# Linear attention between two half FFNs: k by token through VectorE transposes and DMA, key sums in the scores' buffer, a new order of work

## The chip, the core and the metric

The kernel runs on one core of a Trainium2 chip. A core has TensorE (PE in the rows, its weight loads PEld), VectorE (DVE), ScalarE (ACT), GpSimd (POOL) and SyncE (SP), which here only issues DMAs. Each runs its own list of instructions in order and waits on semaphores where its code says so. The metric is device time in microseconds: the median of three runs before is 2390.56 us (2390.17 to 2390.65).

## The reference, cut to what matters

```python
x = x + 0.5 * ffn(layernorm(x));  x = x + attn(layernorm(x));  x = x + 0.5 * ffn(layernorm(x))   # x: (16, 1024, 512)

def attn(x):                       # 16 heads of D = 32, causal linear attention
    q, k, v = split(x @ w_attn)    # q, k = elu(.) + 1
    S = S + k_t[:, None] * v_t[None, :];  z = z + k_t       # running state of a head
    y_t = (q_t @ S) / (sum(q_t * z) + EPS)
    return y @ w_proj

def ffn(x):                        # M = 64, INNER = 16
    s = x @ Win + bin_;  h = relu(s[..., None] * W1 + b1)
    g = sum_h(h * W2) + b2;  return g @ Wout + bout
```

All is float32. The recurrence over tokens is computed in tiles of 128 tokens. In a tile the scores k.q are masked to the causal half and multiplied with v, the state S of the tiles before is applied to q, and S then grows by k^T v of the tile. That last product contracts over tokens, so it needs k with tokens on the partitions, while the projection leaves k with channels on them.

## The kernel before

**Blocks.** The 16 x 1024 tokens are 32 blocks of 512 (`NB`), two to a sequence, each of 4 tiles (`t`) of 128. The loop `for j` has 34 steps. In step j the attention of block j, the second FFN (half 0) of block j-1 and the first FFN (half 1) of block j+2 are done side by side; below, "even" and "odd" is j. An odd block is the second of its sequence: its last tile needs no update of S (`updates`), so two blocks have 7 updates, not 8.

**Steps on TensorE** (lines of the kernel before). Projections q and k by head group g (`project`, through L993): 12 matmuls each of 128x512 in float32r, of which three make one product at near float32 accuracy. `values`: v by token, the same work in two parts of 6. `ff_in` (L1011): both FFNs' first product in two parts of 128 small matmuls. `den` (L1053): the denominators, 4 groups. `scores` (L1085): a tile's k.q of all heads, into the four banks of `att`. `attend` (L1101 and L1110): S.q and the masked scores A times v, again into `att`. `update` (L1121): k^T v. `key` (L1073): four 128x128 transposes of k through the identity. `channels` (L1036): the same for the next block's normalised input. `outer` (L993 with wp): output projection, two parts. `ff_out` (L1027).

**What answers them.** ACT and DVE split each projection into elu parts (L489, L491, L727); DVE adds k up along tokens (`zsum`, L739, into `z2`, two buffers of one group), POOL multiplies with q (L358), PE sums over channels (`den`), DVE takes the reciprocal (`rec`, L750 and L752). Then SP spreads it over the heads' channels (`spread`): 4 DMAs `scratch<-rden` (L258), a wait for their landing, a wait for the end of `ff_in` (whose input shares memory with the target, `xf1` = `rs`), 4 DMAs `xf<-scratch` (L264). DVE multiplies each tile of y with it (`ynorm`, L757), ACT and DVE split the result in high and low parts (`yh` L426, `yl` L681), and only after `yl` of tile t may `scores` of tile t+1 write the same four `att` banks. ACT copies k by token from its bank to `ktok` (L426), a single buffer. Half of each tile's score masks go through ACT and POOL (L426, L362), half through DVE (L764). The FFN's inner part is 16 pairs of ACT and DVE instructions (`hidden`, L464 and L702; the first is L699).

**What sets the order.** Each engine's order is written out by hand in its own loop. Which PSUM bank a product gets follows from `give` and `give_all`, which walk the products in PE's order; `take` on PE then waits until the bank's last user is gone. Rows of before are thus placed by four lists: PE (L1147 to L1219), DVE (L823 to L968), ACT (L550 to L651), SP (L292 to L298).

Of the kernel before, what the change touches and what calls it, by code (L numbers as in the profile page):

```python
# [42 lines left out]
def macaron_kernel(nc, x, w_attn, w_proj, Win, bin_, W1, b1, W2, b2, Wout, bout, out):  # L43
# [10 lines left out]

    ctx = ExitStack()
    with ctx:
# [25 lines left out]
        ktok = sb("ktok", [P, C])  # L82
# [45 lines left out]
        s_pv, s_v, s_kt, s_ktok = (sem(f"s_{n}") for n in ("pv", "v", "kt", "ktok"))  # L128
# [45 lines left out]
        def emptied(kind, b, i):  # L174
# [13 lines left out]
            if kind == "key":  # L188
                return s_ktok, nth_update(b, i)
# [4 lines left out]
        def give(among, *products):  # L194

            for kind, b, i in products:
                there = on(b) and not (kind in ("o0", "o1") and (kind, b, i) in spot) and not (kind in ("up", "key") and not updates(b, i))
# [16 lines left out]
        for j in range(NB + 2):  # L214
            give(ATT + RING, ("k", j, 0), ("k", j, 1), ("q", j, 0), ("q", j, 1), ("k", j, 2), ("k", j, 3), ("q", j, 2),
                 ("den", j, 0), ("q", j, 3), ("v", j, 0), ("key", j, 0))
            if on(j - 1) or on(j + 2):
                give_all("in", j, 0)
            give(ATT + RING, ("v", j, 1))
            give_all("sc", j, 0)  # L220
            give(RING, ("v", j, 2), ("up", j, 0), ("key", j, 1), ("v", j, 3), ("xT", j + 1, 0))
            give_all("sc", j, 1)
            give(RING, ("y", j, 0), ("up", j, 1), ("key", j, 2))
            give_all("sc", j, 2)
            give(RING, ("y", j, 1), ("up", j, 2), ("xT", j + 1, 1))
            give_all("sc", j, 3)
            give(RING, ("y", j, 2))
            give(ATT + RING, ("xT", j + 1, 2), ("xT", j + 1, 3), ("y", j, 3), ("o0", j - 1, 0), ("o1", j + 2, 0),
                 ("key", j, 3), ("up", j, 3), ("o0", j - 1, 1), ("o1", j + 2, 1), ("o0", j - 1, 2), ("o1", j + 2, 2),
# [11 lines left out]
        def _(eng):  # L241
# [25 lines left out]

            load(0)
            load(1)
            eng.dma_start(z2[0:1, 1, :], bout.rearrange("(a n) -> a n", a=1)).then_inc(s_bout, 16)  # L270
# [11 lines left out]
            for h in range(2):  # L282
                eng.dma_start(z2[M * h:M * h + M, 0, :], Wout).then_inc(s_wo, 16)
# [21 lines left out]
        def _(eng):  # L305
# [35 lines left out]
            def wout_lo():  # L341
                e.wait_ge(s_woh, 1)
                eng.tensor_tensor(wo_l[:, :], z2[:, 0, :], f32(wo_h[:, :]), ALU.subtract).then_inc(s_wol, 1)
# [8 lines left out]
            def zsum(b, g):  # L352
                z = z2[:, g % 2, :]
# [29 lines left out]
            for j in range(NB + 2):  # L383
                if on(j):
                    zsum(j, 0)
                if on(j - 1):
                    bias(0, j - 1, 0)
                if on(j):
                    zsum(j, 1)
                    zsum(j, 2)  # L390
                    zsum(j, 3)
                if on(j + 2):
                    bias(1, j + 2, 0)
                    bias(1, j + 2, 1)
                    bias(1, j + 2, 2)
                if on(j):
                    mask(j, 0, 0)
                    mask(j, 0, 2)
                if on(j - 1):
                    bias(0, j - 1, 1)  # L400
# [5 lines left out]
                if on(j - 1):  # L406
                    bias(0, j - 1, 2)
                    bias(0, j - 1, 3)
                if on(j):
# [3 lines left out]
                if on(j + 3):  # L413
                    rstds(L1, j + 3)
                if on(j + 2):
                    bias(1, j + 2, 3)
# [5 lines left out]
        def _(eng):  # L422
# [80 lines left out]
            def key(b, t):  # L503
                e.wait_ge(s_kt, nth_update(b, t))

                e.wait_ge(s_up, nth_update(b, t) - 1)
# [27 lines left out]
            copy(wo_h[:, :], z2[:, 0, :], s_woh)  # L534
# [15 lines left out]
            for j in range(NB + 2):  # L550
                if on(j):
                    project(j, 1, 0)
                    project(j, 1, 1)
                    project(j, 0, 0)
                    project(j, 0, 1)
                if on(j + 2):
                    normalise(L1, j + 2, 0)
                if on(j):
                    project(j, 1, 2)
                    project(j, 1, 3)  # L560
                if on(j + 2):
                    normalise(L1, j + 2, 1)
                    normalise(L1, j + 2, 2)
                if on(j):
                    project(j, 0, 2)
                if on(j + 2):
                    normalise(L1, j + 2, 3)
                if on(j):
                    project(j, 0, 3)
                if on(j + 1):  # L570
                    normalise(L2, j + 1, 0)
                if on(j):
                    key(j, 0)
                    values(j, 0)
                if on(j - 1) or on(j + 2):
                    ff_bias(j)
                    hidden(j, 0)
                    hidden(j, 1)
                if on(j):
                    values(j, 1)  # L580
                if on(j - 1) or on(j + 2):
                    hidden(j, 2)
                if on(j):
                    score(j, 0, 0)
                    score(j, 0, 2)
                if on(j - 1) or on(j + 2):
                    hidden(j, 3)
                    hidden(j, 4)
                if on(j):
                    values(j, 2)  # L590
                if on(j - 1) or on(j + 2):
                    hidden(j, 5)
                    hidden(j, 6)
                    hidden(j, 7)
                if on(j):
                    ysplit(j, 0)
                if on(j - 1) or on(j + 2):
                    hidden(j, 8)
                if on(j):
                    key(j, 1)  # L600
# [644 lines left out]
```

## Time and profile before

| | |
|---|---|
| median of 3 runs | 2390.56 us |
| profiled execution, span | 2391.91 us, 2390.1 us |
| PE busy | 2294.7 us, 96% |
| DVE, ACT, POOL busy | 1940.2, 1426.8, 812.3 us |
| DMA issues of one block | 4 scratch<-rden, 4 xf<-scratch, a store, a load |

How to read it: the span runs from the first to the last instruction of one profiled execution. Matmuls overlap in their pipeline, so a matmul's own duration (0.40 us for 128x512) is longer than the distance between two starts (0.23 us); what a step costs TensorE is read from starts. In a timeline row the bracket is the idle time ahead of it and what ended it.

### The profile page before, as it was taken

The page shows a single profiled execution, that of the slowest core. Times are in us where ns is not written, and L with a number is a line of the kernel's source. Part 1 is how long each engine was busy: PE and PEld are TensorE (multiplying, and loading weights), DVE is VectorE, ACT ScalarE, POOL GpSimd, SP SyncE. Part 2 cuts the span into 40 slices and gives each one's busy share as a digit, 9 for nine tenths or more (in the row PEclk, how much of TensorE's full clock was granted, in tenths as well). Part 3 has the DMA queues.
Part 4 walks back from the last instruction along what each step waited for, and adds up shares of the span by engine and source line. Part 5 has one row for each costly group of instructions (what it writes and reads, how often), then busy time and mean ns, then how long its engine had stood idle before and what let it go on. Part 6 is the DMA issues. An engine that isn't in the chain of part 4 may idle for free.

```text
span 2390.1 us, 74560 instructions
## 1 busy us (share of the span) xinstructions
PE 2294.7 (96%) x32450; PEld 1763.3 (74%) x32450; DVE 1940.2 (81%) x3346; ACT 1426.8 (60%) x2267; POOL 812.3 (34%) x864
## 2 busy tenths in 40 slices
PE   3999999999999999999999999999999999999995
PEld 3777777777777777777777777777777777777773
DVE  6678888888888888888888988888988888887766
ACT  5555656555656555656655656655656655656654
POOL 5233233333333333333333333333333333333311
PEclk7999999999999999999999999999999999999997
DMA  5001102111101111111111111111111111110110
GB/s 172 20 20 37 55 20 56 55 55 37 55 20 56 55 55 38 55 34 42 55 55 40 52 38 38 55 55 44 48 38 38 56 55 49 43 38 20 37 38 36
DMA packets 49592, 111.51 MB, mean 47 GB/s; under 512 B 8177, under 2 KB 10225, under 8 KB 45170
## 3 DMA queue, kind: packets, MB, share of 16 engines
q1 hardware_dynamic: 49266, 106.74, 15.3%
q8 instruction: 256, 4.19, 0.8%
q14 instruction: 70, 0.57, 0.1%
HBM read 72.12 MB, written 34.60 MB: 45 GB/s over the span
## 4 chain that ended last, share of the span: by engine, by line
PE 74%; DVE 15%; issue 4%; POOL 4%; ACT 1%; SPq 1%; DMA 0%; DVEq 0%; POOLq 0%; ACTq 0%
PE bank L993 33%; PE att L993 13%; PE att L1011 6%; PE att L1085 5%; PE att L1110 5%; DVE st L664 3%; DVE res L714 3%; DVE acc_psum L702 2%; PE att L1101 2%; PE bank L1036 2%; PE bank L1073 2%; POOL z L358 2%; PE att L1027 2%; PE bank L1121 1%; DVE xf L692 1%
## 5 line engine op out<-in xcount | busy, mean ns | idle before, releaser
L449 ACT ACTIVATE xhat<-res,nmr,rstd 128x512 f32<-128x512 f32 x384 | 302.2, 808 | 353.8 <-DVE nmr L672 291.0
L464 ACT ACTIVATE ffr<-ffs,b1c,w1c 128x512 f32<-128x512 f32 (+1 forms) x544 | 427.9, 812 | 20.5 <-DVE acc_psum L702 13.9
L702 DVE SCALAR_TENSOR_TENSOR acc_psum<-ffr,w2c,acc_psum 128x512 f32<-128x512 f32 (+1 forms) x510 | 382.6, 750 | 48.8 <-ACT ffr L464 27.6
L362 POOL TENSOR_SCALAR_AFFINE_SELECT A<-A 128x512 f32<-128x512 f32 x256 | 157.0, 638 | 705.0 <-ACT A L426 705.0
L350 POOL TENSOR_TENSOR res<-res,hbout 128x512 f32<-128x512 f32 x256 | 352.2, 1393 | 4.0 <-ACT xhat L449 3.4
L664 DVE BATCH_NORM_STATS2 st<-res 128x6 f32<-128x512 f32 x384 | 260.7, 679 | 16.7 <-DMA res<-in_L_attn_x_dram 11.0
L358 POOL TENSOR_TENSOR z<-qT,z 128x512 f32<-128x512 f32 x128 | 165.9, 1296 | 268.6 <-DVE zc L744 118.3
L993 PE MATMUL att<-xh,wa_h 128*128 128x512 f32 x584 | 235.2, 403 | 1.9 <-DVE xl L681 1.9
L993 PE MATMUL att<-xh,wa_l 128*128 128x512 f32 x584 | 231.3, 396 | 0.0
L993 PE MATMUL att<-xl,wa_h 128*128 128x512 f32 x584 | 231.2, 396 | 0.0
L993 PE MATMUL bank<-wa_h,xh 128*128 128x512 f32 x504 | 214.7, 426 | 0.5 <-issue 0.5
L328 POOL TENSOR_SCALAR nmr<-mv 128x4 f32<-128x4 f32 x96 | 22.1, 230 | 556.4 <-DVE mv L666 556.4
L426 ACT ACTIVATE A<-att 128x512 f32<-128x512 f32 x256 | 138.5, 593 | 106.6 <-PE att L1085 106.6
L993 PE MATMUL bank<-wa_l,xh 128*128 128x512 f32 x504 | 199.1, 395 | 0.4 <-issue 0.4
L993 PE MATMUL bank<-wa_h,xl 128*128 128x512 f32 x504 | 199.0, 395 | 0.0
L692 DVE STREAM_TRANSPOSE xf<-xhat 128x512 f32<-128x512 f32 x256 | 174.7, 696 | 23.5 <-ACT xhat L449 23.4
L764 DVE TENSOR_TENSOR A<-att,tri 128x512 f32<-128x512 f32 x256 | 163.5, 680 | 19.5 <-PE att L1085 19.5
L993 PE MATMUL bank<-xh,wa_h 128*128 128x512 f32 x440 | 176.6, 401 | 0.0
L993 PE MATMUL bank<-xl,wa_h 128*128 128x512 f32 x440 | 173.8, 395 | 0.0
L993 PE MATMUL bank<-xh,wa_l 128*128 128x512 f32 x440 | 173.8, 395 | 0.0
L993 PE MATMUL bank<-wp_h,yh 128*128 128x512 f32 x388 | 172.9, 446 | 0.7 <-DVE yl L681 0.7
L1011 PE MATMUL att<-xf,win 32*64 32x128 f32 x8192 | 149.2, 276 | 20.9 <-DVE xf L692 10.1
(128 smaller groups left out, 4967.2 us busy)
## 6 DMA issues: line engine op xcount, KB each, us to landing
res<-in_L_attn_x_dram SPq DMA_DIRECT2D x32, 1024.0 KB, 5.3
xf<-scratch SPq DMA_DIRECT2D x128, 256.0 KB, 4.4
out_dram<-res SPq DMA_DIRECT2D x32, 1024.0 KB, 4.7
scratch<-rden SPq DMA_DIRECT2D x128, 8.0 KB, 1.5
kT<-in_L_attn_w_attn_dram SPq DMA_DIRECT2D x1, 1024.0 KB, 5.3
qT<-in_L_attn_w_attn_dram SPq DMA_DIRECT2D x1, 1024.0 KB, 10.9
v<-in_L_attn_w_attn_dram SPq DMA_DIRECT2D x1, 1024.0 KB, 14.2
A<-in_L_attn_w_proj_dram SPq DMA_DIRECT2D x4, 256.0 KB, 14.0
```

What stands on the lines that cost most here:

```text
L350: eng.tensor_tensor(r[:, t, :], r[:, t, :], hbout[:, :], ALU.add).then_inc(s_bias[half], 1)
L358: eng.tensor_tensor(z, qT[:, g, :], z, ALU.mult).then_inc(s_zq, 1)
L362: eng.affine_select(out=A[:, h, :, :], in_=A[:, h, :, :], compare_op=ALU.is_ge, fill=0.0, base=0, pattern=[[0, 4], [1, P]], channel_multip ...
L426: eng.activation(dst, src, ACT.Copy).then_inc(done, 1)
L449: eng.activation(xhat[t % 2][:, :], res[b % SLOTS][:, t, :], ACT.Identity, bias=nmr[:, n, b % 2, t:t + 1], scale=rstd[:, n, b % 2, t:t + 1 ...
L464: eng.activation(ffr[i % 2][p, :], ffs[p, :], ACT.Relu, bias=b1c[p, i:i + 1], scale=w1c[p, i:i + 1]).then_inc(s_hr, 1)
L664: eng.bn_stats(st[:, n, o, t, :], r[:, t, :]).then_inc(s_bn[n], 1)
L692: eng.transpose(xf[slot][:, t, :, :].rearrange("p c i -> p (c i)"), xhat[t % 2][:, :]).then_inc(s_tr[half], 1)
L702: eng.scalar_tensor_tensor(psum[p, :], r[p, :], w2c[p, i:i + 1], psum[p, :], ALU.mult, ALU.add).then_inc(s_hm, 1)
L764: eng.tensor_tensor(A[:, h, :, :], att[:, h, :].rearrange("p (g i) -> p g i", g=4), tri[:, :].unsqueeze(1).to_broadcast([P, 4, P]), ALU.mu ...
L993: op = eng.matmul(o, l, r, start=first and i == 1, stop=final and i == n)
L1011: op = eng.matmul(att[M * n:M * n + M, r, 0:P], win[d, c, :], xf[n][d, :, c, :], start=c == 0, stop=c == C // D - 1)
```

## The change

1. TensorE's `key` steps and ACT's `ktok` copies go. In their place DVE transposes k in 32x32 squares into `ks`, which shares memory with `xf0` (free between `ff_in` and the next block's input). SP writes the tile to a DRAM tensor `keys`, waits for it, and reads it back in four DMAs, one to each quarter of the partitions, as k by token.
2. `ktok` has two buffers. The key sums of all four groups lie in `z4`, which is the memory of the scores `A`; `z2` is gone. So the first `zsum` of a block waits for the last `attend` of the block before, and the first score copy waits for `den`.
3. All engines get a new order. On PE `den` stands behind both parts of `ff_in`, and the `channels` steps stand beside other small matmuls.

```diff
+    keys = nc.dram_tensor("keys", [2, 4, D, 4, P], F32, kind="Internal").ap()
+        z4 = A[:, :, :, :].rearrange("p h g n -> p h (g n)")
-        ktok = sb("ktok", [P, C])
+        ktok = sb("ktok", [P, 2, C])
+        ks = xf[0][:, :, :, :].rearrange("p t c i -> p t (c i)")
-        z2 = sb("z2", [P, 2, BLK])
 # SP
+            def key(b, t):
+                n = nth_update(b, t)
+                s = n % 2
+                e.wait_ge(s_kt, n)
+                e.wait_ge(s_ktok, 64 * (n - 2))
+                eng.dma_start(keys[s].rearrange("h i r n -> (h i) (r n)"), ks[:, t, :]).then_inc(s_kw, 16)
+                e.wait_ge(s_kw, 16 * n)
+                e.wait_ge(s_up, n - 2)
+                for r in range(4):
+                    eng.dma_start(ktok[D * r:D * r + D, s, :].rearrange("i (h n) -> i h n", h=4),
+                                  keys[s, :, :, r, :].rearrange("h i n -> i h n")).then_inc(s_ktok, 16)
                 if on(j):
+                    key(j, 0)
                     spread(j)
+                    key(j, 1)
+                    key(j, 2)
+                    if updates(j, 3):
+                        key(j, 3)
 # ACT
-                copy(ktok[:, :], bank[spot["key", b, t][0]][:, :], s_ktok)
             def score(b, t, h):
-                e.wait_ge(s_walo, 4)
+                e.wait_ge(s_den, 4 * b + 4)
 # DVE
             def transposed(half, b, t):
+                if not half:
+                    e.wait_ge(s_kw, 16 * (nth_update(b, t) if updates(b, t) else nth_update(b, t) - 1))
+            def key(b, t):
+                w = slice(t * P, t * P + P)
+                e.wait_ge(s_elu[1], 4 * b + 4)
+                e.wait_ge(s_fi, b + 2)
+                eng.transpose(ks[:, t, :].rearrange("p (r g d) -> p g r d", r=4, g=4),
+                              kT[:, :, w].rearrange("p g (r i) -> p g r i", r=4)).then_inc(s_kt, 1)
             def zsum(b, g):
-                e.wait_ge(s_den, 4 * b + g - 1)
+                e.wait_ge(s_num, 4 * b)
 # PE
-            def key(b, t):
-                for g in range(4):
-                    op = eng.transpose(o[:, g * P:g * P + P], kT[:, g, w], ident[:, :])
             def update(b, t):
-                e.wait_ge(s_ktok, nth_update(b, t))
+                e.wait_ge(s_ktok, 64 * nth_update(b, t))
-                        op = eng.matmul(o[d, g * D:g * D + D], ktok[:, n], v[:, t, n], start=True, stop=True)
+                        op = eng.matmul(o[d, g * D:g * D + D], ktok[:, s, h * P + g * D:h * P + g * D + D], v[:, t, n],
+                                        start=True, stop=True)
```

SP's list for one even block before, from the spread on (L258 and L264 are `spread`, L252 the store, L248 the load):

```order
L258 DMA scratch<-rden 16x128 x4
L264 DMA xf<-scratch 32x2048 x4
L252 DMA out_dram<-res 128x4x512
L248 DMA res<-in_L_attn_x_dram 128x4x512
```

and now (L277 and L284 are a key's write and its reads, L260 and L266 the spread):

```order
L277 DMA keys<-xf 128x512
L284 DMA ktok<-keys 32x4x128 x4
L260 DMA scratch<-rden 16x128 x4
L266 DMA xf<-scratch 32x2048 x4
L277 DMA keys<-xf 128x512
L284 DMA ktok<-keys 32x4x128 x4
```

One key's five DMAs stand ahead of the spread; those of the other two or three tiles stand between it and the store.

VectorE's list before, up to the first inner FFN step (L750 and L752 are `rec`, L699 is `hidden(j, 0)`):

```order
L692 STREAM_TRANSPOSE xf<-xhat 128x512
L750 TENSOR_SCALAR rden<-bank 128x128
L752 RECIPROCAL rden<-rden 128x128
L664 BN_STATS st<-res 128x6
L666 BN_AGGR mv<-st 128x2
L664 BN_STATS st<-res 128x6
L666 BN_AGGR mv<-st 128x2
L699 TENSOR_SCALAR acc_psum<-ffr,w2c,b2c 128x512
```

and now (L749 is a key's transpose, L771 and L773 are `rec`, L712 and L715 `hidden`):

```order
L749 STREAM_TRANSPOSE xf<-kT 128x4x4x32
L674 BN_STATS st<-res 128x6
L676 BN_AGGR mv<-st 128x2
L712 TENSOR_SCALAR acc_psum<-ffr,w2c,b2c 128x512
L771 TENSOR_SCALAR rden<-bank 128x128
L773 RECIPROCAL rden<-rden 128x128
L715 SCALAR_TENSOR_TENSOR acc_psum<-ffr,w2c,acc_psum 128x512
L749 STREAM_TRANSPOSE xf<-kT 128x4x4x32
```

`rec` stood ahead of the inner FFN's first step and now stands behind it and behind a key's transpose.

TensorE's list before, around the first tile's attention of an odd block, each float32r product cut to its first rows ("..." stands for more of its rows):

```order
L1053 MATMUL bank<-z,heads_of 32x128 x8
L1011 MATMUL att<-xf,win 64x128 x64
...
L1011 MATMUL att<-xf,win 64x128 x64
...
L1085 MATMUL att<-qT,kT 128x128 x16
...
L1101 MATMUL att<-qT,S 32x128 x16
L1110 MATMUL att<-A,v 32x128 x16
L1121 MATMUL bank<-v,ktok 32x32 x16
L1073 MATMUL bank<-ident,kT 128x128 x4
```

and now (L1049 is `ff_in`, L1091 `den`, L1114 `scores`, L1130 and L1139 `attend`, L1151 `update`):

```order
L1049 MATMUL att<-xf,win 64x128 x64
...
L1049 MATMUL att<-xf,win 64x128 x64
...
L1091 MATMUL bank<-A,heads_of 32x128 x16
L1114 MATMUL att<-qT,kT 128x128 x16
...
L1130 MATMUL att<-qT,S 32x128 x16
L1139 MATMUL att<-A,v 32x128 x16
L1151 MATMUL bank<-v,ktok 32x32 x16
```

All of `den` has moved behind `ff_in`, right ahead of the first `scores`, and the transposes are gone.

## Rows read from the trace of the kernel before

**Rows 1.** The page, part 1: busy time, share of the span, instructions.

```profile
PE 2294.7 (96%) x32450; PEld 1763.3 (74%) x32450; DVE 1940.2 (81%) x3346; ACT 1426.8 (60%) x2267; POOL 812.3 (34%) x864
```

**Rows 2.** Waits of PE in total: us, times, longest.

```profile
PE att L1011 <- issue: 9.5, 16, 2.6
...
PE att L1053 <- POOL z L358: 6.1, 15, 0.5
```

**Rows 3.** PE timeline: start, duration, step; `key` and `update` steps of a block.

```profile
1018.74 0.39 PE L993 MATMUL bank<-wa_h,xl 128*128 128x512 f32 x1
1018.97 0.60 PE L1073 MATMUL att<-ident,kT 128*128 128x128 f32 x4
1019.33 0.48 PE L993 MATMUL bank<-wa_h,xh 128*128 128x512 f32 x1
1019.65 0.39 PE L993 MATMUL bank<-wa_l,xh 128*128 128x512 f32 x1
...
1034.69 0.66 PE L1073 MATMUL bank<-ident,kT 128*128 128x128 f32 x4
1035.10 0.48 PE L993 MATMUL bank<-wa_h,xh 128*128 128x512 f32 x1
...
1044.68 0.62 PE L1073 MATMUL bank<-ident,kT 128*128 128x128 f32 x4
1045.24 1.17 PE L1085 MATMUL att<-qT,kT 32*128 32x128 f32 x32
```

**Rows 4.** Busy in two blocks, scores to scores.

```profile
1029.00:1171.60 142.60, 141.00 (x2032) 108.36 (x2032) 119.28 (x207) 86.48 (x140) 49.60 (x52) 1.00 0.15 46
```

**Rows 5.** PE timeline of an odd block, from `den` to the second `scores`.

```profile
1163.57 0.79 PE L1053 MATMUL bank<-z,heads_of 128*32 128x128 f32 x16
1164.28 2.09 PE L1011 MATMUL att<-xf,win 32*64 32x128 f32 x128
...
1169.93 0.50 PE L993 MATMUL bank<-wa_h,xh 128*128 128x512 f32 x1
...
1171.52 1.17 PE L1085 MATMUL att<-qT,kT 32*128 32x128 f32 x32
1172.63 0.50 PE L993 MATMUL bank<-wa_h,xh 128*128 128x512 f32 x1
...
1175.62 0.50 PE L1101 MATMUL att<-qT,S 32*32 32x128 f32 x32
...
1176.94 0.48 PE L1121 MATMUL bank<-v,ktok 128*32 128x32 f32 x32
1177.35 0.66 PE L1073 MATMUL bank<-ident,kT 128*128 128x128 f32 x4
```

**Rows 6.** SP's DMAs in the same block.

```profile
1165.73 2.38 SPq L258 DMA_DIRECT2D scratch<-rden  x4
1170.06 1.70 SPq L264 DMA_DIRECT2D xf<-scratch  x4
```

**Rows 7.** The page, part 6: DMA issues, KB each, median us to landing.

```profile
xf<-scratch SPq DMA_DIRECT2D x128, 256.0 KB, 4.4
out_dram<-res SPq DMA_DIRECT2D x32, 1024.0 KB, 4.7
scratch<-rden SPq DMA_DIRECT2D x128, 8.0 KB, 1.5
```

**Rows 8.** DVE timeline of the same block: transpose, `rec`, first `hidden`, `ynorm`, `yl`.

```profile
1163.17 0.68 DVE L692 STREAM_TRANSPOSE xf<-xhat 128x512 f32<-128x512 f32 x1
1164.42 0.29 DVE L750 TENSOR_SCALAR rden<-bank 128x128 f32<-128x128 f32 x1 [0.58 <-PE bank L1053]
1164.75 0.95 DVE L752 RECIPROCAL rden<-rden 128x128 f32<-128x128 f32 x1
...
1171.61 0.81 DVE L699 TENSOR_SCALAR acc_psum<-ffr,w2c,b2c 128x512 f32<-128x512 f32 x1 [4.34 <-ACT ffr L464]
...
1178.35 0.69 DVE L757 TENSOR_TENSOR att<-att,xf 128x512 f32<-128x512 f32 x1
...
1179.81 0.69 DVE L681 TENSOR_TENSOR yl<-att,yh 128x512 fp32r<-128x512 f32 x1
```

**Rows 9.** DMA engines in 40 slices of 1169 to 1179 us, tenths.

```profile
DMA  2000000009599991968969799830000200000000
```

**Rows 10.** SP's waits in total, then L258's issue duration (ns, min/median/max) and landings.

```profile
SPq L252 <- DVE res L714: 1358.4, 32, 44.5
...
SPq L36 <- PE att L1011: 68.2, 32, 2.5
...
L258 SPq DMA_DIRECT2D scratch<-rden x128: 302/420/1810, 94.2 to 2311.7; - x128
...
DMA to landing us min/median/max: 1.4/1.5/2.9
```

More of the change, by code:

```diff
@@ L196, in give @@
             for kind, b, i in products:
-                there = on(b) and not (kind in ("o0", "o1") and (kind, b, i) in spot) and not (kind in ("up", "key") and not updates(b, i))
+                there = on(b) and not (kind in ("o0", "o1") and (kind, b, i) in spot) and not (kind == "up" and not updates(b, i))
                 if there:
@@ L612, in _ @@
                 if on(j - 1) or on(j + 2):
-                    hidden(j, 11)
+                    hidden(j, 12)
+                if on(j + 1):
+                    channels(j + 1, 1)
+                    channels(j + 1, 2)
                 if on(j):
@@ L862, in _ @@
                     stats(L1, j + 3, 2)
+                if on(j) and carries(j):
+                    carry(j, 3)
+                if on(j):
+                    project(j, 0, 3)
+                    key(j, 0)
+                if on(j + 3):
+                    stats(L1, j + 3, 3)
                 if on(j - 1) or on(j + 2):
@@ L883, in _ @@
                 if on(j - 1) or on(j + 2):
-                    hidden(j, 7)
-                    hidden(j, 8)
+                    hidden(j, 9)
                 if on(j):
+                    update(j, 0)
+                    mask(j, 1, 3)
                     mask(j, 1, 1)
-                    mask(j, 1, 3)
                 if on(j - 1) or on(j + 2):
-                    hidden(j, 9)
                     hidden(j, 10)
-                if on(j):
-                    ynorm(j, 1)
-                    update(j, 1)
+                if on(j) and updates(j, 3):
+                    key(j, 3)
                 if on(j + 1):
@@ L916, in _ @@
                 if on(j - 1) or on(j + 2):
+                    hidden(j, 12)
+                if on(j):
+                    mask(j, 2, 3)
+                    mask(j, 2, 1)
+                    outer(j, 0)
+                    ynorm(j, 2)
+                if on(j + 1):
+                    channels(j + 1, 2)
+                if on(j):
+                    update(j, 2)
+                    ysplit(j, 2)
+                if on(j - 1) or on(j + 2):
+                    hidden(j, 13)
                     hidden(j, 14)
                 if on(j):
+                    mask(j, 3, 1)
+                    mask(j, 3, 3)
+                if on(j + 1):
+                    channels(j + 1, 3)
+                if on(j):
+                    outer(j, 1)
                     ynorm(j, 3)
+                if on(j) and updates(j, 3):
+                    update(j, 3)
                 if on(j - 1) or on(j + 2):
@@ L1182, in _ @@
                 if on(j):
-                    scores(j, 1)
-                    outer(j, 0, 0)
+                    values(j, 3, 1)
                     attend(j, 1)
                     update(j, 1)
-                    outer(j, 0, 1)
-                    key(j, 2)
-                    scores(j, 2)
-                    outer(j, 1, 0)
-                    attend(j, 2)
-                    update(j, 2)
-                    outer(j, 1, 1)
                 if on(j + 1):
```

333 lines of the change are left out of this document (152 added, 181 removed).

## The prediction, made before the changed kernel was run

> **What bounds the kernel now.** I read the shares of busy time first. TensorE is busy 96% of the span, DVE 81%, ACT 60%, POOL 34% [rows 1]: the reader should see that nearly everything that TensorE is spared can come off the time. Next, what TensorE waits for. Beyond start and tail there are two small repeated waits only, 9.5 us ahead of `ff_in` and 6.1 us ahead of `den` [rows 2], 15.6 / 32 = 0.49 us a block. Two blocks, scores to scores, take 142.6 us, TensorE busy in 141.0 of them and DVE in 119.3 [rows 4]: 71.3 us a block. So TensorE is the bound and DVE has some 11.7 us a block left. Last I read one block's DMAs against TensorE's steps [rows 5, 6], because the change puts DMAs on a path that TensorE waits for.
>
> Times inside a block are given from T0, the end of `ff_in`, where `values` starts again (1169.93 in [rows 5]).
>
> **What TensorE is spared.** A `key` step costs, start to next start, 0.36 (1018.97 to 1019.33) and 0.41 us (1034.69 to 1035.10); the one ahead of scores 0.56 (1044.68 to 1045.24) [rows 3], of which I leave 0.10 for the switch of kind that stays. The fourth, in even blocks alone, I take at 0.41 too. That is 1.64 us in an even block and 1.23 in an odd one, mean 1.44.
>
> Between two float32r products stands a toll for each excursion to small float32 matmuls: six float32r matmuls at 0.233 us take 1.40, but 1.59 between `ff_in` and `scores` (1169.93 to 1171.52) [rows 5], so 0.19. Before there are 15 excursions in an even block and 13 in an odd one; the new list has 10 (`den` merges with `scores`, most `channels` with others, keys gone). Four fewer times 0.19 is 0.76; I take 0.70. The two waits of 0.49 [rows 2] go as well: `den` is no longer hurried behind POOL. Sum: 1.44 + 0.70 + 0.49 = 2.63 us a block, 84 us over 32 blocks. ACT's `ktok` copies go too, but ACT waits for others anyway, so that is worth nothing.
>
> **What it adds on DVE.** 7 transposes of 128x512 in two blocks at 0.68 us, the row of the other 32x32 transpose [rows 8]: 4.8 us. The input's pattern has more dimensions; bounds are 0.65 and twice that, and I take the row. DVE then has 124 us of work in two blocks that should last about 141: covered, with 8 to 9 us of idleness a block instead of 11.7, and it must not be late at T0.
>
> **What it adds on SP, and the wait that comes of it.** Before, `rec` starts at 1164.42, 5.5 us ahead of T0; the spread's writes are issued at 1165.73 and its reads at 1170.06, right when `ff_in` ends [rows 5, 6, 8]. SP waits 68.2 us in total for that end [rows 10], 2.1 a block. The last of the 1 MB arrives in the slice that ends at 1175.75 [rows 9], 5.7 us from the issue of the reads; `ynorm` takes place at T0 + 8.4 [rows 8] with time to spare.
>
> Now the chain starts at T0 itself, since `ks` is free only when `ff_in` has ended, and the first key stands ahead of the spread on SP:
> - key's transpose on DVE: ends T0 + 0.9;
> - its 256 KB write to DRAM. No row shows one. Below it stands 8 KB with 1.5 us to landing, above it 1 MB with 4.7 [rows 7]; on the line between them it is 2.3. Landed T0 + 3.3;
> - four reads issued, at 1.70 us for four as L264's [rows 6]: T0 + 5.0. They are not waited for here;
> - `rec`: `den` ends at T0 + 2.9, plus 0.29 + 0.95 [rows 8]: T0 + 4.3, so it is covered by the key;
> - four scratch writes: 2.38 us of issue [rows 6], the last landing 1.5 after its start: 3.5. T0 + 8.5;
> - the spread's reads, 5.7: T0 + 14.2;
> - `ynorm` to the end of `yl`, 1178.35 to 1180.50 = 2.15 [rows 8]: T0 + 16.4.
>
> When does TensorE want it? `scores` of tile 1 write the banks that `yl` frees. Its list from T0: a part of values 1.59; `den` 1.3 (half of it took 0.71, 1163.57 to 1164.28); scores 1.11 (1171.52 to 1172.63); four parts of values, 1.4 each and 0.19: 5.8; attend 1.32; update 0.41; two parts 3.0 [rows 5]. Sum 14.5. In even blocks the first attend has no S.q, and it is 14.0. So TensorE stands still for 1.9 us in odd and 2.4 in even blocks, 2.15 in the mean: a wait that the kernel before does not have. `rec` has lost its 5.5 us of lead, and that is no trifle beside a saving of 2.63.
>
> The Trainium skill (DMA: Bandwidth & Descriptors, "Anatomy of one DMA") gives a DMA 2.0 us of fixed time plus its bytes at 436 GB/s, measured on GpSimd's path, most of it the receipt of the write, heaviest for HBM. The trace disagrees for small ones: 8 KB writes to DRAM land in 1.5 us [rows 7]. By that rule, as an estimate, the key's write would be 2.6 and the scratch writes 2.0, 0.8 us a block later and 26 us more in all, which would turn the forecast into a loss of about 10.
>
> **The other tiles' keys.** SP comes to the second key at T0 + 10.3. Its write stands behind the spread's 1 MB in the queue and lands near 15, its reads near 19; `update` of tile 1 is due, after the wait above, at 16.4 + 1.1 + 0.5 + 1.6 + 1.5 = T0 + 21. The third and fourth follow at 2.3 + 1.7 = 4.0 us each: reads landed by T0 + 23 and 27, wanted at about 28 and 30. All are hidden, the fourth by 3 us. SP's store and load come much later than that: SP waits 1358 us in total ahead of the stores [rows 10]. An edit with no cost: key sums in `A`, since the first `zsum` comes long after the last attend.
>
> **The sum.** 2.63 - 2.15 = 0.48 us a block, 15 us in 32. The profiled execution took 2391.9 us, span 2390.1; the median of the runs is 1.35 lower. So 2391.9 - 15.4 - 1.4 = 2375. Start and tail hold the same work as before.
>
> **Rivals.**
> 1. *The spread lands nearly in time.* With the write at its lower bound, 1.5, and the scratch issues at 302 ns each [rows 10] instead of 2.38 for four, the chain is 0.8 + 1.1 us shorter and the wait some 0.3 to 0.5. Then 2.2 x 32 = 70 us go: 2320. For it: order and waits leave DVE 12 to 13 us of work ahead of `ynorm`, so nothing else would be late. Against it: both at their least at once. Gapless is 2306, the floor.
> 2. *SP's chain is longer, slower than before.* The place is the key's round trip ahead of the spread. The write's upper bound is 4.7, 2.4 more than I take; among the scratch issues one lasted 1.81 us [rows 10], and some of the new ones can be like it. It decides from 0.48 us: with that much more, the gain is gone. At 1.2 us more: (3.35 - 2.63) x 32 = 23 slower, 2413. At the upper bound of the write alone it is 2452.
> 3. *DVE becomes the bound.* Its order before `key(j, 0)` holds four running sums, 7 to 8 elu parts and four transposes; with less slack it may come to that transpose late, and each 0.1 us late shifts the whole chain. At 0.5 us it is 2391, no change. For it: 88% busy with waits on every side. Against it: it idles 4.34 us just behind T0 now [rows 8].
>
> **Chances.** Forecast (2358 to 2392) 0.45, of which 0.34 lies more than 0.2% below the time before, 0.08 within 0.2% and 0.03 above; rival 1 0.20; rival 2 0.22; rival 3 0.13 (0.06 no change, 0.07 slower). A measurement of this kernel can tell 0.2%, 4.8 us, from no change. So faster 0.54, same 0.14, slower 0.32. The range of 8 in 10 reaches to rival 1 and rival 2: 2318 to 2414.
>
> **What would show it.** In the profile after: no 128x128 transposes of kT; PE busy near 2210 us; about 1.9 to 2.4 us of idle on PE ahead of the scores line in each block, ended by DVE's `yl`, some 65 to 70 us in total; DVE waiting ahead of `ynorm` for a DMA `xf<-scratch`; no wait of `update` for `ktok`; ACT's waits longer. Wrong if PE's wait at scores is under 1 or over 3 us a block, if the 256 KB write lands outside 1.8 to 2.8 us, if `update` waits for `ktok`, or if `ff_in` waits for DVE's transposes (rival 3).

## The result, and the profile after

The changed kernel takes 2479.50 us in the median of four runs (2456.91 to 2485.53), the kernel before 2390.61 in four runs (2390.17 to 2391.20): ratio 1.0354, 95% interval 1.0289 to 1.0419. It is slower by 89 us, where I had forecast a gain of 15.

TensorE is busy less, in a longer span (the page, part 1; compare [rows 1]):

```profile
PE 2282.1 (92%) x32002; PEld 1770.9 (71%) x32002; DVE 2040.7 (82%) x3458; ACT 1386.7 (56%) x2155; POOL 868.4 (35%) x864
```

Busy time fell by 12.6 us, idle time rose from 2390.1 - 2294.7 = 95.4 to 2479.5 - 2282.1 = 197.4. What TensorE waits for now, in total (us, times, longest), first rows:

```profile
PE att L1114 <- DVE yl L691: 106.5, 34, 4.6
...
PE bank L1091 <- POOL A L382: 5.9, 26, 0.3
PE att L1049 <- issue: 5.0, 3, 2.2
```

The new idle time is one wait: `scores` for `yl`, 3.3 us a block. There is no row of `update` waiting for `ktok`, and the small waits of [rows 2] are still there in part. The same view of DVE and of SP, one row each:

```profile
DVE att L778 <- DMA xf<-scratch: 107.6, 32, 4.6
```

```profile
SPq L284 <- DMA keys<-xf: 323.0, 107, 6.7
```

So it is the spread's DMA that `ynorm` waits for, in all 32 blocks; SP itself stands still 107 times for the landing of a key's write, 3.0 us in the mean (323.0 / 107). The DMAs (page, part 6; compare [rows 7]):

```profile
xf<-scratch SPq DMA_DIRECT2D x128, 256.0 KB, 4.6
...
keys<-xf SPq DMA_DIRECT2D x112, 256.0 KB, 2.3
ktok<-keys SPq DMA_DIRECT2D x448, 64.0 KB, 1.9
scratch<-rden SPq DMA_DIRECT2D x128, 8.0 KB, 1.4
```

An odd block; T0, where `values` starts again behind `ff_in`, is 1205.62 (compare [rows 5, 6, 8]). SP, DVE, TensorE:

```profile
1206.47 0.34 SPq L277 DMA_DIRECT2D keys<-xf  x1
1208.99 1.75 SPq L284 DMA_DIRECT2D ktok<-keys  x4
1210.78 1.81 SPq L260 DMA_DIRECT2D scratch<-rden  x4
1213.64 1.70 SPq L266 DMA_DIRECT2D xf<-scratch  x4
1215.43 0.37 SPq L277 DMA_DIRECT2D keys<-xf  x1
1222.34 1.74 SPq L284 DMA_DIRECT2D ktok<-keys  x4
```

```profile
1205.73 0.71 DVE L749 STREAM_TRANSPOSE xf<-kT 128x512 f32<-128x512 f32 x1 [0.50 <-PE att L1049]
...
1208.69 0.95 DVE L773 RECIPROCAL rden<-rden 128x128 f32<-128x128 f32 x1
...
1221.74 0.70 DVE L778 TENSOR_TENSOR att<-att,xf 128x512 f32<-128x512 f32 x1 [4.23 <-DMA xf<-scratch]
...
1223.10 0.69 DVE L691 TENSOR_TENSOR yl<-att,yh 128x512 fp32r<-128x512 f32 x1
```

```profile
1208.23 1.17 PE L1114 MATMUL att<-qT,kT 32*128 32x128 f32 x32
...
1216.46 0.48 PE L1151 MATMUL bank<-v,ktok 128*32 128x32 f32 x32
...
1223.85 1.77 PE L1114 MATMUL att<-qT,kT 32*128 32x128 f32 x32 [3.92 <-DVE yl L691]
1225.55 1.11 PE L1074 MATMUL bank<-ident,xhat 128*128 128x128 f32 x4
```

Up to the spread's reads the chain came as worked out: reads issued at T0 + 8.0 here (8.4 in the median of the 32 blocks; 8.5 forecast), `rec` done at 4.0 (4.3). Then `ynorm` starts 8.1 us after the first read was issued (7.2 in the median). Last, the same `scores` step takes 1.77 us up to its last end where the first one took 1.17, and four 128x128 transposes behind it take 1.11, where such steps took 0.60 to 0.66 in [rows 3]. The windows say why (columns: stretch, length, busy time of PE, PEld, DVE, ACT, POOL, then granted clock, DMA share, GB/s):

```profile
1215.00:1219.00 4.00, 4.00 (x106) 3.27 (x106) 2.40 (x4) 3.20 (x5) 2.67 (x4) 1.00 0.98 217
1219.00:1223.00 4.00, 0.93 (x4) 0.40 (x3) 1.26 (x2) 0.53 (x2) 0.00 (x0) 1.00 0.31 82
1223.00:1227.00 4.00, 3.15 (x38) 2.83 (x39) 2.89 (x6) 1.88 (x5) 0.65 (x2) 0.66 0.40 131
1227.00:1231.00 4.00, 4.00 (x108) 3.14 (x107) 2.40 (x5) 3.13 (x6) 0.57 (x1) 0.92 0.26 72
```

TensorE stands still, and when it resumes the granted clock is at the lower level, 1.2 GHz, for over 3 of the next 8 us (0.66 and 0.92 in the mean of the two stretches). Over the whole execution:

```profile
core 0: 2479.5 us, clock 0.958
```

Before it was 0.985. With two levels, 1 and 0.5 of 2.4 GHz, that is 2 x 0.042 x 2479.5 = 208 us at the lower one, and 2 x 0.015 x 2390.1 = 72 us before: 137 us more.

### The profile page after: what moved, and what is told of

It reads as the page before. It is cut to its first block, busy times and chain, and to the rows that moved or that the text cites. A ratio compares the mean times of both kernels' runs of the same rounds, so it can differ in the third digit from the quotient of the medians.

```text
span 2479.5 us, 74647 instructions
## 1 busy us (share of the span) xinstructions
PE 2282.1 (92%) x32002; PEld 1770.9 (71%) x32002; DVE 2040.7 (82%) x3458; ACT 1386.7 (56%) x2155; POOL 868.4 (35%) x864
## 4 chain that ended last, share of the span: by engine, by line
PE 67%; DMA 13%; DVE 9%; SPq 6%; issue 3%; ACT 2%; POOL 0%; DVEq 0%; ACTq 0%; POOLq 0%
PE bank L1031 31%; PE att L1031 15%; DMA xf<-scratch 8%; PE att L1114 5%; PE att L1139 4%; PE att L1049 3%; DMA keys<-xf 3%; PE bank L1074 3%; SPq L284 3%; PE bank L1065 3%; DVE acc_psum L715 2%; DMA scratch<-rden 2%; PE att L1065 2%; SPq L260 2%; PE att L1130 2%
## 5 line engine op out<-in xcount | busy, mean ns | idle before, releaser
L715 DVE SCALAR_TENSOR_TENSOR acc_psum<-ffr,w2c,acc_psum 128x512 f32<-128x512 f32 (+1 forms) x510 | 379.5, 744 | 42.7 <-ACT ffr L488 29.5
L1114 PE MATMUL att<-qT,kT 32*128 32x128 f32 x4096 | 167.1, 305 | 106.5 <-DVE yl L691 106.5
L1114 PEld LDWEIGHTS att<-qT,kT 32*128 32x128 f32 x4096 | 140.7, 205 | 136.1 <-DVE yl L691 124.9
L1031 PE MATMUL bank<-wp_h,yh 128*128 128x512 f32 x512 | 220.2, 430 | 2.1 <-issue 1.8
L1031 PE MATMUL att<-xh,wa_h 128*128 128x512 f32 x512 | 206.3, 403 | 1.9 <-DVE xl L691 1.9
L1031 PE MATMUL bank<-xh,wa_h 128*128 128x512 f32 x512 | 205.8, 402 | 0.0
L382 POOL TENSOR_TENSOR A<-qT,A 128x512 f32<-128x512 f32 x128 | 194.6, 1539 | 31.6 <-DVE qT L740 26.4
L1031 PE MATMUL att<-xl,wa_h 128*128 128x512 f32 x512 | 202.8, 396 | 0.0
L1031 PE MATMUL att<-xh,wa_l 128*128 128x512 f32 x512 | 202.7, 396 | 0.0
L1031 PE MATMUL bank<-wp_h,yl 128*128 128x512 f32 x512 | 202.5, 395 | 0.0
L1031 PE MATMUL bank<-wp_l,yh 128*128 128x512 f32 x512 | 202.2, 395 | 0.0
```

Source lines behind the costliest of these rows:

```text
L382: eng.tensor_tensor(z, qT[:, g, :], z, ALU.mult).then_inc(s_zq, 1)
L715: eng.scalar_tensor_tensor(psum[p, :], r[p, :], w2c[p, i:i + 1], psum[p, :], ALU.mult, ALU.add).then_inc(s_hm, 1)
L1031: op = eng.matmul(o, l, r, start=first and i == 1, stop=final and i == n)
L1114: op = eng.matmul(att[:, h, g * P:g * P + P], kT[d, g, w], qT[d, g, w], start=True, stop=True)
```

## The experiments

Every ratio below is to the kernel before, run again beside the experiment (medians 2390.9 to 2393.1 us). Waits, busy times and clocks are those of one profiled execution.

### A late spread in the kernel before, and nothing else

One extra 256 KB write, landed and waited for, ahead of the spread's reads; and two.

```diff
 # SP, spread, ahead of the four reads
+                for x in range(1):          # second kernel: range(2)
+                    eng.dma_start(spare[x], f32(wa_h[:, 0, 0:512])).then_inc(s_spare, 16)
+                    e.wait_ge(s_spare, 16 * (1 * b + x + 1))
```

> The kernel before with one change: ahead of the spread's four reads SP writes 256 KB of weights to a DRAM tensor that nothing reads and waits for the landing, in every block. No instruction of the other engines changes, no key is made by DMA. So the denominators' spread comes some 2.6 us later and nothing else is different. My theory (only the lateness of the spread counts, and a stall of TensorE costs its length and then some time at its lower clock): TensorE waits about 1.8 us a block for yl ahead of scores, 58 us in all, and if that already brings the clock down in most blocks 20 to 60 us more: 2450 to 2510. Rival (the loss of the changed kernel comes from its own instructions, its order or its traffic, and a late spread by itself costs its wait alone): 2440 to 2450, granted clock unchanged at 0.985.

> As the kernel with one extra write ahead of the spread's reads, now with two of them, each waited for: the spread comes about 5.3 us later than in the kernel before. My theory: TensorE waits about 4.4 us a block, 141 us, and runs some 3.5 to 4 us a block at the lower clock behind it, 50 to 70 us more: 2580 to 2610, granted clock about 0.95. Rival (a stall costs its length alone): about 2530, clock 0.985.

One write: 2414.46 us (2412.18 to 2421.36), ratio 1.0099 [1.0083, 1.0115]. Two: 2544.79 (2542.66 to 2549.91), 1.0642 [1.0626, 1.0658]. TensorE's wait with one write, then with two, then the page's busy times and the clock with two:

```profile
PE att L1090 <- DVE yl L686: 9.8, 19, 1.0
```

```profile
PE att L1090 <- DVE yl L686: 104.6, 33, 4.6
```

```profile
PE 2347.3 (92%) x32450; PEld 1806.9 (71%) x32450; DVE 1945.3 (76%) x3346; ACT 1430.7 (56%) x2267; POOL 811.2 (32%) x864
```

```profile
core 0: 2544.2 us, clock 0.959
```

With one write I had the wait six times too large (58 us expected, 9.8 measured): the reads go out 2.0 us later than before, not 2.6, and `ynorm` follows them after 7.1 us in the median, where I had reckoned with the 8 of the one block shown. So that kernel decides little, except that waits of up to 1.0 us leave the clock at 0.983. The second is the clean one. Its instructions are those of before, the wait is that of the changed kernel (104.6 and 106.5), and so is the clock (0.959 and 0.958). Its span is 154.1 us longer: 101.5 of idle time and 52.6 of busy time for the same 32450 matmuls. Those 52.6 us are the price of 137 us more at the lower level. By its time alone, 2544.8, this kernel lies nearer to the rival's 2530 than to my 2580 to 2610, but both had been worked out with a wait of 141 us. With the idle time measured, a stall that costs its length alone would give 2391.7 + 101.5 = 2493 and a clock of 0.985; so the rival falls by the 52 us that are missing and by the clock.

### TensorE busy in the wait

```diff
 # PE, ahead of scores(j, 1)
+                    values(j, 3, 0, spare=True)
+                    values(j, 3, 0, spare=True)
                     values(j, 3, 0)
```

> The changed kernel, in which TensorE does the first half of the values of tile 3 three times over, right ahead of the second scores (12 more matmuls, 2.8 us a block, into the bank that the real ones then overwrite). Nothing else moves. The changed kernel lasts 2479.5 us; TensorE waits there 3.3 us a block and its clock is at the lower level for 209 us, against 76 before. Theory (the wait also costs the clock): the work fits into the wait, so the wait falls to about 0.5 us, the clock stays at the higher level, and with 90 us more work the time falls by half of 133 us: 2410 to 2425. Rival (the clock falls for another reason, or costs nothing since TensorE has slack then): 2475 to 2490.

2429.18 us (2425.71 to 2432.78), ratio 1.0157 [1.0135, 1.0179], though 12 matmuls a block more are done. The wait falls to 15.9 us and the clock comes back:

```profile
core 0: 2430.3 us, clock 0.984
```

The time is 4 us above the range that I had given. 90 us of useless work (32 x 2.8) made the changed kernel 50 us faster: it took the place of 90.6 us of waiting, and the rest is the clock. The page has TensorE busy for 2321.6 us, only 39.5 more than in the changed kernel, though 90 us of work were added; so 50 us of its busy time there were the lower clock. That is the second proof of the clock's part, on the changed kernel itself.

### Is the spread slowed by the next key's DMA behind it?

```diff
 # SP, between spread(j) and key(j, 1)
+                    e.wait_ge(s_rs, 64 * (j + 1))
```

> The changed kernel, in which SP waits for the landing of the spread's four reads before it goes on to the second tile's key. In the changed kernel they land 8.1 us after the first is issued, before the change 5.7. Theory A (the 256 KB key write behind them in the queue takes its share of the DMA engines): landing back to 5.7 to 6.2, the wait at the second scores down from 3.3 to 1.0 to 1.6 us a block, the clock mostly back: 2350 to 2400. Rival (the slower landing comes from what stands ahead of the reads, or from the DRAM): no change, 2465 to 2490, or more if later keys come late.

2462.01 us (2447.42 to 2482.74), ratio 1.0301 [1.0241, 1.0360]. Its interval overlaps that of the changed kernel. SP's reads and the key's write behind them:

```profile
1196.18 1.70 SPq L266 DMA_DIRECT2D xf<-scratch  x4
1203.79 0.34 SPq L277 DMA_DIRECT2D keys<-xf  x1
1205.81 1.74 SPq L284 DMA_DIRECT2D ktok<-keys  x4
```

With nothing behind them the reads still take 7.6 us here, 7.0 in the median of the blocks, against 7.2 in the changed kernel. Contention with the key's write is worth 0.2 us at most, and that rival falls. The 5.7 us that the expectation gives for the kernel before were my own misreading: in its trace the last of the four reads lands 7.2 us after the first was issued, in the median. The rows show another thing: the key's write, alone in the queue, lands in 2.0 us.

### No key DMAs at all

The update multiplies with a constant tile in place of k by token; the VectorE transposes stay.

```diff
 # SP
             def key(b, t):
-                eng.dma_start(keys[s].rearrange("h i r n -> (h i) (r n)"), ks[:, t, :]).then_inc(s_kw, 16)
...
 # PE, update
-                e.wait_ge(s_ktok, 64 * nth_update(b, t))
+                e.wait_ge(s_kt, nth_update(b, t))
```

> The changed kernel without any DMA of the keys: VectorE's transposes stay, update multiplies a constant tile in place of k by token and waits only for the transpose. It leaves the round trip through DRAM out. Theory B (den behind ff_in alone already makes the spread late): rec ends at T0 + 4.3, 3.5 for the scratch writes, 5.7 for the reads, 2.15 to yl: 15.7 against 14.25 wanted, a wait of 1.4 us a block, clock kept: 2345 to 2365. Rival (all of the loss is the keys' DMAs): wait near 0, 2300 to 2315. Rival (none of it is): 2470 or more.

2409.10 us (2400.86 to 2409.37), ratio 1.0065 [1.0044, 1.0085], 44 us above my range. The wait:

```profile
PE att L1100 <- DVE yl L677: 64.0, 34, 2.7
```

The granted clock is 0.975. 2.0 us a block remain although no key stands ahead of the spread. So of the 3.3 us the key's DMAs are 1.3 (the spread's reads go out at T0 + 7.3 in the median instead of 8.4). The other 2.0 go with the rest of the new order, in which `rec` ends at T0 + 4.4 in the median instead of 4.5 us ahead of T0; the place of `den` was not changed back by itself in any run.

### The order of before with the new keys

`den`, the spread and the FFN's product stand as in the kernel before; keys come behind the spread. The edit against the changed kernel, cut to its two main places; the other engines' lists and the two buffers `z2` are those of the kernel before as well, here and in the second version (whose expectation speaks of key sums in the scores' buffer; its code keeps `z2`).

```diff
 # SP
-                    key(j, 0)
                     spread(j)
+                    key(j, 0)
 # PE
+                    den(j, 2)
+                    den(j, 3)
                 if on(j - 1) or on(j + 2):
                     ff_in(j, 0)
...
-                    den(j, 2)
-                    den(j, 3)
                     scores(j, 0)
```

> The order of the kernel before (den ahead of ff_in, scores as before, z2 kept) with keys by VectorE and DMA: SP issues the spread first, then the keys; the first update stands behind the second scores. Theory (the lead of the reciprocal is what counts): no wait at the second scores, 1.44 us of key steps and some 0.3 of excursions gone, a new wait of about 0.5 ahead of ff_in for the denominators' bank: 2335 to 2360, faster than before. Rival (VectorE's transposes or the keys' DMAs cost in themselves): 2391 or more.

2584.59 us (2574.05 to 2587.55), ratio 1.0799 [1.0770, 1.0827]. Its waits are of my making:

```profile
PE bank L1024 <- ACT v L446: 79.2, 31, 3.0
PE bank L1144 <- DVE xl L690: 43.2, 31, 1.4
```

Products were given banks whose last reader came late. The time lies in the rival's range (2391 or more), but with these waits it says nothing on the keys. A second version moved those readers ahead:

> Keys through VectorE's transposes and DMA and key sums in the scores' buffer, as in the changed kernel, but in the order of the kernel before: denominators ahead of the FFN's first product, the spread first in SP's list, keys behind it; the copies of v and the next block's channels moved so that no PSUM bank is asked for before its last reader is done. My theory: the loss comes from the place of the denominators and the key ahead of the spread, so here TensorE's wait for yl is under 0.5 us a block and the saving of 1.4 us (keys) plus about 0.3 (excursions) a block shows: 2336 to 2370, granted clock 0.985 or more. Rival (the DMA keys themselves cost more than they spare, by VectorE's transposes or by traffic beside the spread): 2395 or more, with TensorE waiting for ktok or for yl. If PSUM banks are still asked for too early, PE's waits name banks and not yl, and the time is above 2400 without speaking for either.

2412.60 us (2405.04 to 2418.93), ratio 1.0095 [1.0074, 1.0116]: my theory (2336 to 2370) missed, and the time lies in the rival's range. Rows of its waits:

```profile
PE bank L1144 <- DMA ktok<-keys: 19.0, 25, 2.0
PE bank L1084 <- POOL z L380: 17.4, 46, 0.7
PE att L1107 <- DVE yl L691: 13.4, 32, 0.8
```

The one long wait is gone, but PE is busy only 32 us less than before, where I had expected 54 (32 x 1.7), and stands idle 45 us more, in small pieces. The largest are for `ktok`, as the rival has it, but as much comes from POOL and `yl`; the last kernel below shows that keys by DMA can gain. Why the busy time fell so little stays open. The clock is 0.985 in this execution, which is the fastest of the four; the other three had 0.982 to 0.984.

### The mis-sized step itself: the spread read back by tile

`ynorm` of tile 0 needs a quarter of the spread, yet waits for all of it. From here on the changed kernel is kept, and SP alone is rearranged. First, all reads by tile with the keys between them:

```diff
 # SP, spread: for tile 0; the same for tile 1 behind key 1, for tiles 2 and 3 behind key 2
+                    eng.dma_start(rs[D * g:D * g + D, :, t * P:t * P + P],
+                                  scratch[b % 2, 4 * g:4 * g + 4, t, :].unsqueeze(0)
+                                  .to_broadcast([D, 4, P])).then_inc(s_rst[t], 16)
 # DVE, ynorm
-                e.wait_ge(s_rs, 64 * (b + 1))
+                e.wait_ge(s_rst[t], 64 * (b + 1))
```

> The changed kernel with one thing undone in another way: the spread is read back by tile instead of by head group. First four DMAs of 64 KB for tile 0, then key 1, four for tile 1, key 2, eight for tiles 2 and 3, key 3; ynorm of a tile waits for its own tile alone. Order of all other engines, key sums and DMA keys stay. My theory (the 8.0 us from the first read's issue to the last landing are the step that was mis-sized, and the clock's loss hangs on that wait): tile 0 lands about 3.6 us after the first issue instead of 8.0, yl is done by T0 + 13.9, TensorE's wait ahead of scores falls from 106.5 us to under 20 us in all, granted clock back to 0.98 or more, and the saving of 2.0 to 2.6 us a block shows: 2307 to 2335. Rival A (the new order or the DMA keys cost time in themselves): wait gone, but above 2350. Rival B (the wait moves on: update of tile 1 waits for ktok, or ynorm of tile 1 for its read, since 12 more DMAs stand in SP's list): PE waits named ktok or a second yl of over 1 us a block, 2340 to 2400.

2467.00 us (2462.84 to 2476.22), ratio 1.0315 [1.0293, 1.0338]: rival B in kind, though 67 us above its range.

```profile
PE bank L1158 <- DMA ktok<-keys: 44.4, 16, 4.0
...
PE bank L1081 <- DVE xl L698: 31.9, 20, 3.6
PE att L1121 <- DVE yl L698: 14.4, 14, 2.5
```

The wait for `yl` fell from 106.5 to 14.4 us, as forecast, and came back elsewhere. Each group now stands behind a round trip of a key, and each key behind reads; the fourth one, in even blocks, is late by 2.8 us in the mean (44.4 / 16).

Then the reads of tiles 1 to 3 as four DMAs of 192 KB straight behind tile 0:

> As the kernel that reads the spread by tile, but coarser: four DMAs of 64 KB for tile 0, then at once four of 192 KB for the other three tiles, then the keys of tiles 1 to 3. My theory: the wait at the first scores is gone as there, but key 1's write stands behind 768 KB in the queue, its reads land near T0 + 21 while update of tile 1 is due near T0 + 19, so 1 to 2.5 us a block of waiting for ktok come in and with it some of the lower clock: 2345 to 2410. Rival (the queue lets the key's write pass, no wait): as the other kernel, 2307 to 2335.

2423.18 us (2416.54 to 2426.24), ratio 1.0121 [1.0102, 1.0141], 13 us above my range. The theory's wait (2.2 us a block) and its place (tile 1 in 31 of the 39) were right:

```profile
PE bank L1160 <- DMA ktok<-keys: 71.9, 39, 3.1
```

Then key 1 ahead of those four:

> As the kernel with four reads of 64 KB for tile 0 and four of 192 KB for the rest, but key 1's write and reads stand between the two groups in SP's list. In the coarser kernel tile 0 was read in time and the wait of 106 us for yl fell to 9, but update of tile 1 waited 1.9 us a block for ktok (71.9 us in all), because key 1's write stood behind 768 KB. My theory (waits on this chain and the clock behind them are the whole loss): ktok is in time, waits for yl and ktok together stay under 25 us, granted clock 0.98 or more, PE busy near 2230: 2325 to 2350. Rival (the second part of the spread is now late for ynorm of tile 1): PE waits 0.5 to 1.5 us a block for yl or A, 2355 to 2400. Rival (the new order has a loss of its own that no wait shows): no wait over 25 us and yet above 2360.

2410.17 us (2404.07 to 2427.76), ratio 1.0093 [1.0062, 1.0124]: the first rival in kind, 10 us above its range. DVE's wait for the second group holds up the update of S behind it, whose bank TensorE wants for a transpose:

```profile
PE bank L1083 <- DVE S L812: 40.2, 28, 3.9
```

Last, each group of reads goes between a key's write and the wait for its landing, so that none stands behind a round trip:

```diff
 # SP, key(b, t, between=None)
                 eng.dma_start(keys[s].rearrange("h i r n -> (h i) (r n)"), ks[:, t, :]).then_inc(s_kw, 16)
+                if between:
+                    between()
                 e.wait_ge(s_kw, 16 * n)
 # SP, the order
                     spread(j)                                   # reads tile 0 only
-                    key(j, 1)
-                    key(j, 2)
+                    key(j, 1, lambda: spread_tiles(j, 1, 2))
+                    key(j, 2, lambda: spread_tiles(j, 2, 4))
```

> The changed kernel with the spread's reads in three groups, each waited for by its own tiles: tile 0 (four DMAs of 64 KB) ahead of key 1, tile 1 (four of 64 KB) between key 1's write and the wait for its landing, tiles 2 and 3 (four of 128 KB) between key 2's write and its wait. So no group stands behind a round trip that it does not need. The kernels before it each shortened one wait and lengthened another (yl 106 us to 14, then ktok 72, then the second tile's spread, 59 us of VectorE's waiting). My theory (the wait ahead of scores and what SP's serial list does to the other tiles, with the clock behind them, are all of the loss): PE's waits for yl, ktok and for banks that VectorE frees together under 30 us, clock 0.98 or more, PE busy 2225 to 2240, and so 2325 to 2350, faster than before. Rival (256 KB writes queued beside reads take 4 us and more, whatever the order, so key 1 is late again): ktok waits of 1 us a block, 2360 to 2400.

2336.86 us (2334.91 to 2342.13), ratio 0.9766 [0.9750, 0.9782], as forecast: faster than before by 55 us, and than the changed kernel by 143. Page, waits, clock, and SP in an even block:

```profile
PE 2232.6 (95%) x32002; PEld 1733.1 (74%) x32002; DVE 2036.4 (87%) x3458; ACT 1380.5 (59%) x2155; POOL 869.0 (37%) x864
```

```profile
PE att L1120 <- DVE yl L697: 11.1, 13, 2.1
...
PE bank L1157 <- DMA ktok<-keys: 1.9, 3, 0.8
```

```profile
core 0: 2340.3 us, clock 0.983
```

```profile
1226.13 1.74 SPq L259 DMA_DIRECT2D xf<-scratch  x4
1227.97 0.38 SPq L281 DMA_DIRECT2D keys<-xf  x1
1228.39 2.79 SPq L259 DMA_DIRECT2D xf<-scratch  x4
1231.28 1.80 SPq L290 DMA_DIRECT2D ktok<-keys  x4
```

TensorE's list here is that of the changed kernel, step for step. Only SP's DMAs differ, and what ynorm waits for.

The control, the same three groups in the kernel before:

> The kernel before with the spread read back in the same three groups (tile 0, tile 1, tiles 2 and 3, four DMAs each, at once one behind the other) and ynorm waiting for its own tiles, nothing else. It tells whether the 55 us by which the last kernel beats the one before come from the change or from the finer spread alone. My theory: TensorE waits only 0.5 us in all for yl in the kernel before, so an earlier first tile gives nothing: 2386 to 2396. Rival (the finer spread is a gain of its own): under 2380. A loss, by eight more DMAs in SP's list or by 512-byte rows, would show as a wait for yl: over 2400.

2390.79 us (2387.31 to 2391.28), ratio 0.9993 [0.9983, 1.0003]. The finer spread gives nothing by itself; the 55 us come only with the change.

## Why the prediction was wrong, point by point

Per block, from the profiled executions (89.4 / 32 = 2.79 us):

| step | forecast | measured |
|---|---|---|
| TensorE's work: keys and excursions | -2.14 | -2.04 in the changed kernel, -1.94 in the last one |
| the two waits that go (measured: all idle time but the wait for `yl`) | -0.49 | -0.12 |
| the wait for `yl` | +2.15 | +3.31 |
| the clock | no term | +1.64, by the kernel with two writes |
| sum | -0.48 | +2.79 |

How the column comes out: two writes ahead of the spread gave 52.6 us of busy time for the same lower-level time, so -12.6 - 52.6 = -65.2 us is work that went (/ 32 = 2.04); idle time without the wait for `yl` fell from 94.9 to 90.9; the wait rose from 0.5 to 106.5. The filler kernel gives the same split by another way: 2294.7 - (2321.6 - 89.6) = 62.7 us of work that went, 1.96 a block.

The forecast was off by 3.27 us a block. Half of it is the clock, which the sum left out (1.64); a third is the wait, worked out too short (1.16); the rest is small waits and work that did not go (0.37 and 0.10).

1. **The spread's reads, 5.7: the step that was mis-sized.** `ynorm` starts 7.2 us behind the first read in the median of 32 blocks (6.7 to 8.1). I took the end of the last busy slice of the DMA engines [rows 9] for the landing. The landing itself was to be had from the trace of before. Of its four reads in [rows 6] this is the last one, asked for by itself:

```profile
L264 SPq DMA_DIRECT2D xf<-scratch x1: 417/417/417, 1171.3 to 1171.3; - x1
...
DMA to landing us min/median/max: 6.7/6.7/6.7
```

1171.3 + 6.7 is T0 + 8.1, and `ynorm` stood at T0 + 8.4 [rows 8]: 0.3 us to spare in this block, 1.2 in the median of the 32, and not the 2.6 that 5.7 leaves. The group took 7.2 us in the median before the change too, so nothing slowed it; it was misread. The median landing of one DMA, 4.4 us [rows 7], isn't that of a group of four. With 7.2 in place of 5.7 and the 8.4 of the trace in place of 8.5 the wait comes out at 2.15 + 1.5 - 0.1 = 3.5; 3.3 was measured, over the 3 that I had named as the point where the working is wrong.

2. **A wait was priced at its length: the larger failure.** That put the clock at nothing, where it took 1.64 us a block, over three times what was to be gained. Even with the right wait the forecast would have been 2391.9 + (3.31 - 2.63) x 32 - 1.4 = 2412, inside my range and 67 us short. The kernel with two extra writes shows this part by itself, the filler takes it away again.

3. **The rest of the chain held, in part by luck.** Reads at T0 + 8.4 (8.5), the key's write at 2.3 us in the median of all (2.3), 8 KB writes 1.4 to 1.5, the key's transpose 0.70 (0.68), no wait for `ktok`, DVE idle ahead of `ynorm`. Two errors of half a microsecond cancel in the mean: from the key's first read to the first scratch write SP took 2.2 us (1.7 forecast), from there to the spread's reads 3.0 (3.5). The Trainium skill (DMA: Bandwidth & Descriptors, "Anatomy of one DMA") would give, as an estimate, 2.6 us for the write by its rule of 2.0 us fixed plus the bytes at 436 GB/s; measured were 2.3 in the median, and 2.0 with nothing else queued.

4. **The saving held, 1.9 to 2.0 of 2.14 us.** Of the two small waits only 0.12 of 0.49 went: the one for POOL only changed its name (L1091, 5.9 us against 6.1). The 2210 us of busy time that the prediction names don't follow from its own terms: the two waits are idle time, so 2294.7 - 32 x 2.14 = 2226 was the figure. The changed kernel had 2282.1, the last one 2232.6.

5. **Rivals.** Rival 1 didn't come: the wait did not shrink. Rival 2 named the right side but a wrong place, the key's write and the scratch issues ahead of the spread; the write took what was forecast and the reads were issued on time. It had 0.22, and its highest price, 2452, is 27 us under the measured time, since none of the prices had the clock in them. Rival 3 didn't come: DVE reached `ynorm` at T0 + 11.9 in the block shown and waited there.

What stays open: how the clock falls with a single wait. With one extra write (19 waits, longest 1.0 us) it stayed at 0.983; with no key DMAs (34 waits, mean 1.9, longest 2.7) it was 0.975; with SP's extra wait (34, mean 2.8) 0.965; with a mean of 3.2 it was 0.959. The length of a single wait doesn't settle it: in the changed kernel a wait of 3.6 us that ends at 638.9 us has a granted clock of 1.00 behind it (640 to 644 us), and one of 2.0 us that ends at 1077.3 has 0.57 (1077 to 1081 us).

## What to carry to other kernels

On an engine that is busy 96% of the time, a repeated wait of 3 us costs about one and a half times its length (154 us for 101.5 here), so a step that spares 2 us and brings such a wait is a loss; look how much slack a transfer has before its lead is taken. Read the landing of the last DMA of a group, not the group's median. Where a consumer needs only a part of a transfer, let it wait for that part, and put the other parts where no one else stands behind them: splitting alone still left +0.9 to +3.2% in three orders, and only with the reads between a write and the wait for its landing did +3.5% become -2.3%, with TensorE's list unchanged.

## What the runs showed of the hardware that was not expected

- The same 32450 matmuls took 52.6 us more of busy time when TensorE waited 105 us in 33 pieces (clock 0.959 against 0.985). 45 us more of idle time in over a hundred small pieces left it at 0.985 in the profiled execution, 0.982 to 0.984 in three others.
- Four DMAs of 256 KB behind one another: each landed later after its own issue than the one ahead of it (medians 3.2, 4.1, 4.8 and 5.9 us in the kernel before, 3.3, 4.3, 5.0 and 5.8 in the changed one, with a key's write behind them).
- A 256 KB write to DRAM lands in 2.0 us alone; the same write behind 1 MB of reads on the queue was waited for 6.9 us (1215.43 to 1222.34), 5.9 in the median of the second keys.
